# First query heads ahead of context, keys and values, from one packed input array per core

## The diff under test

The first group's queries are projected ahead of the context's transposes, keys and values, and their weights are split head by head (128x512) rather than in pairs (128x1024). The first head makes all its high x high products first, then the two others. Tile 0 of x is centred on VectorE before the position arithmetic, and tile 1 on ScalarE. The eight first loads (x, half of the first query weights, context, the other half, first keys, first values, second query weights) come from one array per core, in that order. ScalarE does the swap of the first queries before that of the first keys, with the splits of the second query weights between them; on VectorE the first cosine product of the keys moves behind both of the second query weights' low parts. GpSimd gives the low part of the second value weights to VectorE. The mask is an addend made by one operation instead of a minimum made by two. The third query weights' low parts move ahead of the softmax steps of group 0.

```diff
-LOADS = [("K", 0), ("V", 0), ("Q", 0), ("Q", 1), ("K", 1), ("V", 1), ("Q", 2), ("K", 2), ("O", 0)]
+LOADS = [("Q", 0), ("K", 0), ("V", 0), ("Q", 1), ("K", 1), ("V", 1), ("Q", 2), ("K", 2), ("O", 0)]
...
@@ -140,9 +139,9 @@
         unit_b = {1: o_b[0], 2: o_b[1], 4: o_b[1]}
 
-        x_in, c_in = ([sem(f"{n}_in{t}") for t in range(TILES)] for n in "xc")
+        x_in, c_in = [sem(f"x_in{t}") for t in range(TILES)], sem("c_in")
         pos_in, mask_in, gates_in, ffn_in = (sem(n) for n in ("pos_in", "mask_in", "gates_in", "ffn_in"))
-        early_in = {k: sem(f"early_in{k}") for k in "KVQ"}
...
@@ -180,8 +180,10 @@
             n = LOADS.index((kind, i))
             raw = stage[:, n % SLOTS, :]
             if kind == "Q":
-                raw = raw.rearrange("p (a c n) -> p a c n", a=PAIRS, c=C)
-                return [(raw[:, p], wq_hi[:, i % 2, p], wq_lo[:, i % 2, p]) for p in range(PAIRS)], PAIRS * i
+                raw = raw.rearrange("p (h c n) -> p h c n", h=GROUP, c=C)
+                step = 2 if i else 1
+                heads = [slice(h, h + step) for h in range(0, GROUP, step)]
+                return [(raw[:, h], wq_hi[:, i % 2, h], wq_lo[:, i % 2, h]) for h in heads], PAIRS * (i + 1) * (i > 0)
...
-            for t in range(TILES):
-                sp.dma_start(x_sb[:, t, :], x_v[:, t, :]).then_inc(x_in[t], 16)
-            for t in range(TILES):
-                sp.dma_start(ctx_sb[:, t, :], ctx_v[:, t, :]).then_inc(c_in[t], 16)
-
-            def load_part(n, j, parts, signal):
-                kind, i = LOADS[n]
-                size = SLOT_W // (2 if kind == "K" else 1) // parts
-                cols = slice(j * size, (j + 1) * size)
-                sp.dma_start(stage[:, n % SLOTS, cols], {"Q": wq, "K": wk, "V": wv}[kind][i][:, cols]).then_inc(signal, 16)
-
-            load_part(0, 0, KU, early_in["K"])
-            load_part(0, 1, KU, slot_in[0])
-            load_part(2, 0, PAIRS, early_in["Q"])
-            load_part(2, 1, PAIRS, slot_in[2])
-            load_part(1, 0, 2, early_in["V"])
-            load_part(1, 1, 2, slot_in[1])
-            load(3)
+            half = SLOT_W // PAIRS
+            tile, keys = TILES * E, C * KU * D
+            ends = list(accumulate((0, E, E, half, tile, half, keys, SLOT_W, SLOT_W)))
+            x_0, x_1, wq_a, ctx_in, wq_b, wk_0, wv_0, wq_1 = (head[:, a:b] for a, b in zip(ends, ends[1:]))
+            sp.dma_start(x_sb[:, 0, :], x_0).then_inc(x_in[0], 16)
+            sp.dma_start(x_sb[:, 1, :], x_1).then_inc(x_in[1], 16)
+            sp.dma_start(stage[:, 0, 0:half], wq_a).then_inc(early_in, 16)
+            sp.dma_start(ctx_sb[:, :, :], ctx_in).then_inc(c_in, 16)
+            sp.dma_start(stage[:, 0, half:], wq_b).then_inc(slot_in[0], 16)
+            sp.dma_start(stage[:, 1, 0:keys], wk_0).then_inc(slot_in[1], 16)
+            sp.dma_start(stage[:, 2, :], wv_0).then_inc(slot_in[2], 16)
+            sp.dma_start(stage[:, 3, :], wq_1).then_inc(slot_in[3], 16)
             sp.dma_start(mask_i[:, :], mask).then_inc(mask_in, 16)
             sp.wait_ge(gathers_out, 1)
...
@@ -356,7 +343,6 @@
             for p in range(PAIRS):
                 sin_q(0, p)
                 sum_q(0, p)
-            low_second("V", 1)
             for p in range(PAIRS):
...
@@ -392,8 +378,8 @@
             def high(kind, i, j):
                 n = LOADS.index((kind, i))
-                if i == 0 and j == 0 and kind in early_in:
-                    act.wait_ge(early_in[kind], 16)
+                if (kind, i) == ("Q", 0) and j < PAIRS:
+                    act.wait_ge(early_in, 16)
                 else:
                     act.wait_ge(slot_in[n % SLOTS], 16 * (n // SLOTS + 1))
                 await_parts_used(act, kind, i, j)
@@ -455,40 +441,49 @@
                 nc.scalar.activation(norm[:, 1, t0:t1], norm[:, 0, t0:t1], ACT.Sqrt).then_inc(root_ok, 1)
 
+            def centre_last():
+
+                t = TILES - 1
+                act.wait_ge(x_in[t], 16)
+                nc.scalar.activation(xn[:, t, :], x_sb[:, t, :], ACT.Copy, accum_out=total[:, :]).then_inc(total_ok, 1)
+                act.wait_ge(total_ok, 1)
+                nc.scalar.activation(minus[:, :], total[:, :], ACT.Copy, scale=-1.0 / E).then_inc(minus_ok, 1)
+                act.wait_ge(minus_ok, 1)
+                nc.scalar.activation(xn[:, t, :], x_sb[:, t, :], ACT.Identity, bias=minus[:, :]).then_inc(xn_ok[t], 1)
+
             act.wait_ge(warm_ok, 1)
             nc.scalar.activation(warm_out[:, :], warm[:, :], ACT.Sqrt)
-            for t in range(TILES):
-                high_x(t)
+            centre_last()
+            high_x(0)
+            high_x(1)
+            for h in range(GROUP):
+                high("Q", 0, h)
             high_ctx(0)
             high_ctx(1)
-            high("K", 0, 0)
-            high("K", 0, 1)
-            high("Q", 0, 0)
-            high("Q", 0, 1)
             roots(0, TILES, 1)
+            high_keys(0)
             high("V", 0, 0)
+            high("V", 0, 1)
             act.wait_ge(rows_t, 1)
             tables(cos_k_t, sin_k_t, st_b, k_table_ok)
-            empty_unit(0)
-            high("V", 0, 1)
             act.wait_ge(rows_q_t, 1)
             tables(cos_q_t, sin_q_t, res_b[0], q_table_ok)
+            swap_q(0, 0)
             high("Q", 1, 0)
-            swap_q(0, 0)
+            empty_unit(0)
             high("Q", 1, 1)
-
             swap_q(0, 1)
-            high_keys(1)
             empty_unit(1)
             empty_unit(2)
+            high_keys(1)
             high("V", 1, 0)
             high("V", 1, 1)
             swap_q(1, 0)
             swap_q(1, 1)
+            high("Q", 2, 0)
             act.wait_ge(gates_in, 16)
             nc.scalar.activation(gates[:, 2:4], gates[:, 0:2], ACT.Tanh).then_inc(gate_ok, 1)
-            high("Q", 2, 0)
             exponentials(0)
             empty_unit(3)
             empty_unit(4)
@@ -559,18 +554,38 @@
                         ins = pe.transpose(to_b[:, at:at + P], what[:, t, n * D:(n + 1) * D], ident[:, :])
                 ins.then_inc(done, 1)
+            def head_of(g, h):
+
+                return q_b[h // 2][:, (h % 2) * TOK:(h % 2 + 1) * TOK], wq_hi[:, g % 2, h], wq_lo[:, g % 2, h]
+
+            def first_head():
+
+                to, hi, lo = head_of(0, 0)
+                for t in range(TILES):
+                    pe.wait_ge(x_hi, t + 1)
+                pe.wait_ge(w_hi_ok["Q"], 1)
+                for c in range(C):
+                    nc.tensor.matmul(to, hi[:, c, :], xt_hi[:, c, :], start=c == 0, stop=False)
+                pe.wait_ge(x_lo, TILES)
+                for c in range(C):
+                    nc.tensor.matmul(to, hi[:, c, :], xt_lo[:, c, :], start=False, stop=False)
+                pe.wait_ge(w_lo_ok["Q"], 1)
+                for c in range(C):
+                    nc.tensor.matmul(to, lo[:, c, :], xt_hi[:, c, :], start=False, stop=c == C - 1)
+
+            def project_head(g, h):
+                to, hi, lo = head_of(g, h)
+                pe.wait_ge(w_lo_ok["Q"], GROUP + PAIRS * (g - 1) + h // 2 + 1 if g else h + 1)
+                for c in range(C):
+                    ins = passes(to, (hi[:, c, :], lo[:, c, :]), (xt_hi[:, c, :], xt_lo[:, c, :]), c == 0, c == C - 1)
+                if h % 2:
+                    ins.then_inc(q_done, 1)
+
             def project_q(g, p):
-                n = PAIRS * g + p
-                pe.wait_ge(w_lo_ok["Q"], n + 1)
-
-                need(pe, q_cos_ok, n - 1)
-                for h in range(2):
-                    cols = slice(h * D, (h + 1) * D)
-                    for c in range(C):
-                        ins = passes(q_b[p][:, h * TOK:(h + 1) * TOK],
-                                     (wq_hi[:, g % 2, p, c, cols], wq_lo[:, g % 2, p, c, cols]),
-                                     (xt_hi[:, c, :], xt_lo[:, c, :]), c == 0, c == C - 1)
-                ins.then_inc(q_done, 1)
+
+                need(pe, q_cos_ok, PAIRS * (g - 1) + p + 1)
+                for h in range(2 * p, 2 * p + 2):
+                    project_head(g, h)
             def project_unit(j):
                 kind, u = UNITS[j][0:2]
@@ -592,8 +607,8 @@
                 else:
                     t = UNITS[j][2]
                     toks = slice(t * P, (t + 1) * P)
-                    pe.wait_ge(w_lo_ok["V"], chunks("V", u))
                     for c in range(C):
+                        pe.wait_ge(w_lo_ok["V"], C // 2 * u + c // 2 + 1)
                         ins = passes(to_b[:, :], (ct_hi[:, c, toks], ct_lo[:, c, toks]),
                                      (wv_hi[:, c, :], wv_lo[:, c, :]), c == 0, c == C - 1)
                     ins.then_inc(v_done, 1)
@@ -668,23 +683,24 @@
             for _ in range(WARM[0]):
                 nc.tensor.matmul(q_b[0][:, 0:P], ident[:, :], ident[:, :], start=True, stop=True)
             for t in range(TILES):
-                pe.wait_ge(xn_ok, t + 1)
+                pe.wait_ge(xn_ok[t], 1)
```

(113 more changed lines are left out.)

## The computation

```python
# x, ctx: (32, 64, 512) f32; 32 query heads, 8 key/value heads, D = 128
def attention(query, ctx, pos, mask, Wq, Wk, Wv, Wo):
    q = (query @ Wq) ...  # 512 -> 32 * 128
    k = (ctx @ Wk) ...    # 512 -> 8 * 128
    v = (ctx @ Wv) ...
    q = q * cos[pos] + rotate_half(q) * sin[pos]
    k = k * cos[pos] + rotate_half(k) * sin[pos]
    scores = where(mask == 0, -1e9, q @ k.T / sqrt(128))
    return (softmax(scores) @ v) @ Wo

x = x + tanh(g_xattn) * attention(layernorm(x), ctx, pos, mask, Wq, Wk, Wv, Wo)
x = x + tanh(g_ffn) * (layernorm(x) @ tile(kernel, 8).reshape(512, 512))
```

## Where the time went without the edit

| what | before |
|---|---|
| time, median of 3 runs | 169.16 us (168.92 to 182.5) |
| the profiled execution's own time | 169.17 us |
| its span on the slowest core (core 3) | 167.4 us |
| spans of the 8 cores | 165.1 to 167.4 us |
| TensorE (PE) busy | 155.8 us (93%) |
| VectorE (DVE) busy | 128.3 us (77%) |
| ScalarE (ACT) busy | 94.4 us (56%) |
| GpSimd (POOL) busy | 92.1 us (55%) |
| chain that ended last | PE 66%, DVE 17%, issue 5%, ACT 4%, POOL 4%, DMA 2% |
| swap half, L382 q_swap (64 partitions) | 593 ns each, two to a swap |
| split of 128x1024, ScalarE high part, L382 wq_hi | 1058 ns each |

### Its profile

The page is one execution under the profiler, slowest core; times in us unless marked ns, Lnnn a source line. Parts: engine busy times, 40 slices in busy tenths (PEclk is TensorE's granted clock), DMA queues, the critical chain, the costliest instruction groups (busy, mean ns, idle before and its releaser), DMA issues.

```text
span 167.4 us, 2732 instructions; the slowest of 8 cores (165.1 to 167.4 us)
## 1 busy us (share of the span) xinstructions
PE 155.8 (93%) x1041; PEld 138.4 (83%) x1041; DVE 128.3 (77%) x176; ACT 94.4 (56%) x141; POOL 92.1 (55%) x60
## 2 busy tenths in 40 slices
PE   6489999999999699999999999999989999999990
PEld 6379998999689598997898989979869978668870
DVE  0785799989769999998999479649797833975374
ACT  3075978857786639188548373862971546462020
POOL 1600269649929996359209880898599398300000
PEclk9999999999999999999999999999999999999999
DMA  4799938997104229963395606015600000000003
GB/s 136 180 235 406 274 135 268 218 359 229 61 0 133 117 92 321 280 192 102 151 268 237 241 10 251 0 31 223 215 35 4 0 0 2 0 6 0 0 0 125
DMA packets 5293, 23.18 MB, mean 138 GB/s; under 512 B 864, under 2 KB 1376, under 8 KB 3232
## 3 DMA queue, kind: packets, MB, share of 16 engines
q1 hardware_dynamic: 5040, 22.74, 42.4%
q0 software_dynamic: 96, 0.26, 0.4%
q10 hardware_dynamic: 144, 0.00, 0.0%
HBM read 22.48 MB, written 0.52 MB: 137 GB/s over the span
## 4 chain that ended last, share of the span: by engine, by line
PE 66%; DVE 17%; issue 5%; ACT 4%; POOL 4%; DMA 2%; DVEq 0%; POOLq 0%; ACTq 0%
PE bank L546 18%; PE bank L548 17%; PE bank L547 17%; PE bank L623 7%; DVE probs L889 4%; PE bank L651 3%; PE bank L552 2%; DMA pos_i<-in_pos 2%; POOL q_rot L342 2%; ACT q_swap L382 2%; PE bank L633 2%; DVE soft L887 2%; DVE probs L881 2%; POOL q_swap L330 2%; DVE wq_lo L840 1%
## 5 line engine op out<-in xcount | busy, mean ns | idle before, releaser
L330 POOL TENSOR_TENSOR q_swap<-q_swap,sin_q_t 128x512 f32<-128x512 f32 x16 | 24.4, 1522 | 23.6 <-ACT q_swap L382 23.6
L546 PE MATMUL bank<-xt_hi,wq_lo 128*128 128x256 f32 x128 | 36.7, 287 | 0.0
L547 PE MATMUL bank<-xt_lo,wq_hi 128*128 128x256 f32 x128 | 36.0, 281 | 0.0
L548 PE MATMUL bank<-xt_hi,wq_hi 128*128 128x256 f32 x128 | 36.0, 281 | 0.0
L342 POOL TENSOR_TENSOR q_rot<-q_cos,q_swap 128x512 f32<-128x512 f32 x16 | 28.9, 1808 | 2.2 <-DVE q_cos L873 0.9
L546 PE MATMUL bank<-wo_hi,o_lo 128*128 128x512 f32 x64 | 26.5, 414 | 1.3 <-DVE o_lo L902 1.3
L547 PE MATMUL bank<-wo_lo,o_hi 128*128 128x512 f32 x64 | 25.3, 396 | 0.0
L548 PE MATMUL bank<-wo_hi,o_hi 128*128 128x512 f32 x64 | 25.3, 396 | 0.0
L840 DVE TENSOR_TENSOR wq_lo<-stage,wq_hi 128x1024 fp32r<-128x1024 f32 x16 | 23.0, 1447 | 2.0 <-ACT wq_hi L382 2.0
L547 PEld LDWEIGHTS bank<-xt_lo,wq_hi 128*128 128x128 f32 x128 | 24.1, 188 | 0.0
L546 PEld LDWEIGHTS bank<-xt_hi,wq_lo 128*128 128x128 f32 x128 | 24.1, 188 | 0.0
(11 more groups left out here) (127 smaller groups left out, 307.2 us busy)
## 6 DMA issues: line engine op xcount, KB each, us to landing
stage<-in_wo SPq DMA_DIRECT2D x8, 1024.0 KB, 5.9
stage<-in_wq SPq DMA_DIRECT2D x7, 1024.0 KB, 7.1
stage<-in_wk SPq DMA_DIRECT2D x3, 512.0 KB, 8.2
stage<-in_wq SPq DMA_DIRECT2D x2, 512.0 KB, 10.5
stage<-in_wv SPq DMA_DIRECT2D x2, 512.0 KB, 13.3
stage<-in_wv SPq DMA_DIRECT2D x1, 1024.0 KB, 5.6
x_sb<-in_x SPq DMA_DIRECT2D x2, 256.0 KB, 3.4
ctx_sb<-in_ctx SPq DMA_DIRECT2D x2, 256.0 KB, 5.7
```

What stands on the lines that cost most here:

```text
L330: nc.gpsimd.tensor_tensor(sw, sw, across(sin_q_t, 2), ALU.mult).then_inc(q_sin_ok, 1)
L546: nc.tensor.matmul(to, a_lo, b_hi, start=start, stop=False)
L547: nc.tensor.matmul(to, a_hi, b_lo, start=False, stop=False)
L548: return nc.tensor.matmul(to, a_hi, b_hi, start=False, stop=stop)
```

## Expected

TensorE was taken to bound the kernel. From 169.2 us, plus 1.9 us for scores waiting on GpSimd's rotation, minus 0.8 us for the split leaving the second mask, came 170.3 us, range 166.8 to 172.6 us.

## Timing with the edit

Change in run time: +3.6%.

The changed kernel takes 175.42 us (median of 4 runs, 175.23 to 175.59) where the kernel before takes 169.33 us; the ratio is 1.0357, with a 95% interval from 1.0326 to 1.0388. It is slower by 6.1 us. All ratios here, and every time given for the last two experiments, are from runs in which neither half of the chip ran at a lower clock than the other.

A forecast was written before the change was run, and what follows sets the result against it.

The forecast's parts named there:

- The queries start earlier: Head: TensorE begins on queries at about 9.5 us, not on keys at 12.70 us, pulling about 3 us of projection forward.
- TensorE is ready for the first scores 1 to 2 us earlier: Head: 3 us pulled forward, less context transposes and perhaps another microsecond of waits, brings TensorE to the scores 1 to 2 us earlier.
- The rotation chain puts the scores off: Before first scores: late key cosine product, then 7.5 us of GpSimd sums and sines; scores at about 37 us, 1.9 us later.
- A wait on TensorE costs its length: At the first scores: TensorE waits for GpSimd, counted only as scores starting 1.9 us later, with no term for the clock.
- Moving the third query weights' split off the second mask gains 0.8 us: Before the second mask: low parts taking 2.35 us leave the chain; about 0.8 us of it should reach the end.
- The strongest way to the other side, the packed array: Head: one-array loads arrive much earlier, rotation moves up, TensorE keeps 3 us and 0.8 us: 165.4 us; faster by over 2%: 0.13.

The follow-up runs named there:

- the last two experiments: Changed kernel with keys' rotation forward and third query weights' split out of the softmax (170.8 us); then also GpSimd's split and second cosine product put back (168.5 us).

## Review

### Why the prediction was wrong

The prediction was 170.3 us with a range from 166.8 to 172.6 us and 12% for slower by over 2%. Measured was 175.42 us against 169.33 us before. The main cause of the 6.1 us is the order of work on the helping engines, not the work: three orders on ScalarE, VectorE and GpSimd around the first softmax. Put back one after the other, with the queries still first, they took the time from 1.0357 times that of the kernel before to 1.0221, to 1.009 and to 0.9960 times.

In the changed kernel the loss adds up along the chain of waits: the first scores start 3.69 us late, they take 1.79 us longer at the low clock, and the first softmax, with half of the third query weights' split inside it, takes 1.45 us longer; 0.66 us is won back ahead of the second mask. That makes 6.3 us, and the span of the slowest core grew by 6.2 us. The forecast had 1.9 us for the first of these, nothing for the second and the third, and 0.8 us for the last.

- **The queries start earlier: right.** A start at about 9.5 us was forecast; it came at 8.64 us, against 12.70 us for the first projection before.
- **TensorE is ready for the first scores 1 to 2 us earlier: wrong.** It finished the second queries at 35.16 us, against 35.10 us before. The earlier start is worth 4.06 us, and another 1.73 us came as the 24 key matmuls took 2.83 us and not 4.56 us (before, 16 of them followed each other by 0.21 us, and now all by 0.12 us). Against it stand 1.17 us for the context transposes inside the busy stretch, a wait of 2.69 us for the scaled table rows, which VectorE made behind the split of the first values (loaded at 17.9 us), and 1.64 us as the clock was at 0.50 after that wait: the transposes of those rows and the first values took 7.57 us (0.77 + 6.80) where they had taken 5.93 us (0.35 + 5.58). Together that leaves 0.3 us, and small gaps take it. The forecast had 1 us for the waits and nothing for the clock. In the changed kernel this is not on the chain, as the scores wait for GpSimd anyway. With all three orders put back the same wait (2.98 us) and the same low clock were there, and the kernel took 0.4% less than before.
- **The rotation chain puts the scores off: right in mechanism, too small.** The key cosine product was put at 29.5 to 30 us and came at 29.56 us. But 0.83 us passed from there to GpSimd's first sum, for the product itself and the hand-over, and the forecast had nothing for that. The three sums and two sines were put at 7.5 us, from the shortest of each before (sums there took 1.60 to 2.16 us, sines 1.34 and 1.90 us), and took 8.4 us: the last sine and sum took 1.71 and 2.33 us beside VectorE's splits of weights. The scores started at 38.79 us, not at 37 us, 3.7 us later than before where 1.9 us was forecast.
- **A wait on TensorE costs its length: the step that was missing.** After the 3.63 us of waiting the granted clock was 0.50 until about 45.5 us, and the scores took 3.68 instead of 1.89 us, all of it on the chain. With the keys' rotation put forward the wait vanished and they took 1.89 us again. With the wait filled by idle matmuls, the scores took 1.90 us, and from their start to the transposes 9.12 us passed against 11.24 us.
- **Moving the third query weights' split off the second mask gains 0.8 us: nearly right there, and paid for elsewhere.** The second mask no longer stands behind that split and follows the second scores by 2.04 and not by 2.70 us, so 0.66 us is won, on all eight cores alike. But the forecast did not ask where the split had gone. One half of 2.3 us stood between the maxima and the sums of the first softmax, where only an exponential of 0.63 us leaves room. Taken out of there, beside the keys' rotation put forward, it took the ratio from 1.0221 to 1.009, which is 2.2 us, and the 0.66 us stayed won.
- **GpSimd's split given to VectorE: not in the forecast at all.** With the keys' rotation put forward, that split and the last cosine product of the second queries stood ahead of the first mask, which started at 39.05 us though the scores had ended at 36.28 us. In the changed kernel the late keys hide this: as the scores themselves are late, the mask waits for them. With both moves put back as well the mask started at 36.97 us and the time fell by another 2.3 us, from 170.8 to 168.5 us. That includes a low clock which is gone with them: from the transposes to the second scores 4.51 us passed and not 5.89 us.
- **The strongest way to the other side, the packed array: it changes nothing.** That its loads arrive much earlier did not come true. With eight arrays in place of one the ratio to the kernel before was 1.0363 against 1.0357, and the split of the first values' weights started at 17.66 to 19.12 us on the eight cores, against 18.04 to 18.96 us in three runs of the same chip with one array.

What an order costs depends on what else is late, so the gains of the edits are not the terms of the sum above: with the keys' rotation alone put forward the first scores started 4.4 us earlier and the kernel took 2.3 us less (by the ratios), since the wait moved to the next place in the order that was too late. The Trainium skill, "SBUF — State Buffer", section "Who interferes with whom", says that a VectorE instruction with two SBUF inputs contends with a GpSimd instruction that reads SBUF. The trace agrees: GpSimd's last sum ahead of the scores, which started with a split of 128x1024 on VectorE, took 2.33 us where its first took 1.30 us, while that split took 1.21 us. The other way round, the split inside the softmax started within a sum of GpSimd and took 2.33 us, where such a split took 1.23 us with GpSimd idle.

What stays open is what the time would be with the low clock alone taken away. The rows give 1.79 us for the scores behind the wait, and the run with the idle matmuls agrees (1.90 us for the scores and not 3.68 us), but it also put them off, and a filling of the right length was not tried. Also open is what each of the last two moves is worth alone, and why the clock falls behind one wait and not behind another of the same length.

### What to carry to other kernels

Moving work forward on the bound engine pays only if everything that its next join needs moves too: follow each helping engine's in-order stream to that join, and count what was put ahead of the last operand. When work leaves one place on the chain, find where it lands, and compare it with the gap it is to fill (2.3 us into 0.63 us here). Where a forecast makes TensorE wait for some microseconds, price the work behind the wait at the low clock as well (3.68 us and not 1.89 us for the scores here).

### What the runs showed of the hardware

- In the changed kernel two waits of TensorE, of 2.69 and 3.63 us, were each followed by a granted clock of 0.50. With the keys' rotation put forward a wait of 1.43 us left it at 1.00, and one of 3.46 us let it fall to 0.50.
- The length of a wait does not settle it. In the profile with the split out of the softmax as well, the wait ahead of the first transposes was 1.92 us on core 1 and 1.91 us on core 6. On core 1 the clock was 0.50 from 44 to 47 us and the work from the transposes to the second scores took 5.86 us; on core 6 it stayed at 1.00 and took 4.50 us.
- A plain fp32 matmul of 128x128 took 0.22 us at a granted clock of 1.00, where a transpose of the same size took 0.11 us and an fp32r matmul of 128x256 0.12 us from start to start.
- Before the change the first 16 key matmuls, from 12.70 to 16.25 us, followed each other by 0.21 us, which is also their cadence at a granted clock of 0.50 in the changed kernel (42.8 to 44.3 us), while the granted clock of that stretch reads 1.00.
- The same loads, in the same order and sizes, from one array and from eight: no difference in when they were ready that is larger than that between cores.
